# A relation-wise graph convolution with residual layer norm: another order of its products and sums, and one short block summed transposed

## The chip, the cores and the metric

The kernel runs on one core of a Trainium2 chip. The metric is the device time of one call in microseconds (us), the median of several runs. A separate execution under the hardware profiler gives the page and the trace.

## What is computed

```python
h_self = input @ W_self.T + b_self
H_all = jnp.einsum('rod,nd->rno', W_rel, input) + b_rel[:, None, :]
msg_to_heads = H_all[rel, tails]
msg_to_tails = H_all[rel + R, heads]
agg = jax.ops.segment_sum(msg_to_heads, heads, num_segments=N) + jax.ops.segment_sum(msg_to_tails, tails, num_segments=N)
return jax.nn.relu(h_self + agg)
...
x = _layernorm(x + _L0_gnn_ref(...), axis=-1)
```

There are N = 625 nodes with D = 512 features, R = 8 relations and 20,625 edges (heads, tails, relation). Each of the 16 weight matrices (8 relations, 2 directions) is 512x512, all in float32.

## The kernel before

**Tiles.** The 625 nodes are 5 blocks of 128 rows (NB = 5); the last block, number 4, holds only 113 (LASTP). Sums over edges are made by matrix products: for each relation a 625x625 matrix A counts the edges between a pair of nodes, and the kernel adds A^T H and A H' for the two directions, H and H' being the transformed features. PSUM banks 0 to 4 hold the five blocks of the result in float32 throughout; a bank is 128 rows by 512 features. Every float32 operand is split in a high and a low float16 part, and A holds small whole numbers, so that each product with H is done twice, once with either part.

**Stages.** (1) The self term: 60 products into banks 0 to 4 (L1193, L1200), which VectorE (DVE) moves to `acc` with the bias (`take_self`). (2) The seeded groups, 50 of them, n = 0 to 49: each makes one block of H of one of the first ten weight matrices with 12 products of 512 columns (`h_products`, L1172); between them TensorE (PE) sorts the edges (`ranks`, `move`). ScalarE (ACT) seeds banks with the bias (`seed`), clears room in the one-hots (`take_room`) and takes the high part of H; DVE the low part. (3) Relations 0 to 7. `relation` walks 20 steps s. Steps 0 to 9 add A^T H, two steps per block (6 products, then 4), steps 10 to 19 add A H' in the same way: 100 products of 512 columns in all, L1332. Relation 7 is `last_relation` (L1356): block after block in the order ENDS, the last of them in two halves, and behind each block its layer norm.

**Between the products of a relation** stand two kinds of other work, put there by the table P2, one entry per step. `("a", j)`, in the text a0 to a4, is one block of the A of the next relation: six one-hot products of 210 columns (`unit_products`, L1213). Its one-hots come from DVE (`one_hots`: L1014 once and L1019 six times), made two blocks ahead; ACT moves it to SBUF (`unit_out`, L697 and L699), and SP transposes it by DMA (L406). PE waits on `t_in[hb]` before it uses transposed block hb. `("h", j)`, h0 to h7, is one of the eight steps that make a further H with seven products of half matrices where eight would be needed, plus h0, which makes the short block in full (12 products of 512 columns; h1 to h7 have 12 of 256, L1308). It is done in relations 1 to 6. DVE takes each step out of the one bank that they share (`take_step`, L956 and L959), and PE waits for that before the next step. ACT and GpSimd (POOL) then split the taken blocks (`late_high` L684, `late_low` L491), POOL forms sums and differences of weight quarters (`w_sums`, L522) and of x (`x_sums`, L511), and low parts of these and of the weights (`low_t` L529, `low_w` L497). Step h0 waits for all four `low_w` of its weights.

**Order.** Nothing is scheduled by a tool: each engine runs its own hand-written list, and semaphores join them. DVE walks the same table P2 as PE. POOL's list per relation is `relation` of `pool`: four `w_sums`, `late_low` 0, four `low_t`, `late_low` 1, then `low_w` and `late_low` in turn. In relation 0 there are no h steps; there ACT and DVE split the four sums of x (`x_sum_high`, `x_sum_low`), each pair waiting for the one before.

## Time and profile before

| | us |
|---|---|
| median of 3 runs (447.06 to 447.82) | 447.73 |
| the profiled execution's own time | 447.21 |
| its span, first to last instruction | 445.5 |
| PE busy | 427.6 (96%) |
| DVE busy | 314.7 (71%) |
| POOL busy | 224.5 (50%) |
| ACT busy | 212.4 (48%) |

The profile counts an engine busy while an instruction of it runs. The granted TensorE clock is 1.000 of full over the whole span. A product of PE overlaps the next, so that a row of a timeline with a count has a length that goes on a little into the next row; the difference between two starts is what a group costs. The bracket behind a row tells how long the engine was idle before it and what released it.

### The profile page before, as it was taken

The numbers are of one execution on the slowest core, as the hardware profiler recorded it, in microseconds if no ns is written. First come the engines' busy times: TensorE is split into PE (matmuls) and PEld (weight loads), VectorE is DVE, ScalarE is ACT, GpSimd is POOL, SyncE is SP. The second block draws the span as 40 slices with busy tenths as digits, with TensorE's granted clock in tenths as the row PEclk, the third lists the DMA queues.
The fourth block names the chain that finished last, engine by engine and source line by source line (L and its number), as shares of the span: only waits on it lengthen the run. The fifth ranks groups of instructions, "written<-read, shape, count | busy, mean of one in ns | idle before, by whom it ended". The sixth has DMA issues, their size and how long they took to land.

```text
span 445.5 us, 8774 instructions
## 1 busy us (share of the span) xinstructions
PE 427.6 (96%) x2510; PEld 238.2 (53%) x2510; DVE 314.7 (71%) x706; ACT 212.4 (48%) x453; POOL 224.5 (50%) x209
## 2 busy tenths in 40 slices
PE   8999999999999999989989998998999899899995
PEld 5445555545555544546645664664566466466544
DVE  4998888988898985986577566648655774763144
ACT  6477676777776465324323512521352342144433
POOL 4156666676661002927169248627825943772500
PEclk9999999999999999999999999999999999999999
DMA  8833333143313326123121311312130140911011
GB/s 281 295 55 109 100 116 84 60 116 100 115 31 123 104 52 140 30 56 110 31 46 24 110 29 38 109 29 53 23 115 15 40 124 16 156 29 29 16 46 72
DMA packets 38037, 35.96 MB, mean 81 GB/s; under 512 B 30335, under 2 KB 30716, under 8 KB 35950
## 3 DMA queue, kind: packets, MB, share of 16 engines
q1 hardware_dynamic: 32942, 30.66, 26.7%
q10 hardware_dynamic: 2592, 4.72, 3.6%
q0 software_dynamic: 2464, 0.11, 0.5%
q8 instruction: 18, 0.29, 0.3%
q14 instruction: 21, 0.17, 0.1%
HBM read 27.54 MB, written 1.38 MB: 65 GB/s over the span
## 4 chain that ended last, share of the span: by engine, by line
PE 83%; DVE 8%; issue 4%; POOL 2%; ACT 2%; DVEq 1%; POOLq 0%; ACTq 0%
PE bank L1172 29%; PE bank L1332 24%; PE bank L1308 14%; DVE oh L1019 5%; PE bank L1356 5%; PE bank L1213 4%; PE bank L1193 2%; POOL whl L497 2%; PE bank L1236 2%; PE bank L1244 1%; PE bank L1182 1%; PE bank L1200 1%; DVE t L959 1%; ACT Hb L684 1%; DVE oh L1014 1%
## 5 line engine op out<-in xcount | busy, mean ns | idle before, releaser
L1332 PE MATMUL bank<-Hb 128*128 (+1 forms) x700 | 164.8, 379 | 0.0
L1172 PE MATMUL bank<-whl,XT 128*128 128x512 f16 x600 | 141.8, 379 | 0.0
L1332 PEld LDWEIGHTS bank<-Hb 128*128 128x128 f16 x700 | 68.1, 98 | 65.2
L565 POOL DMA_INDIRECT table<-code_i,table_at x76 | 75.6, 995 | 43.9 <-issue 43.9
L1019 DVE TENSOR_SCALAR oh<-iota,edges 128x210 f16<-128x210 f16 x240 | 87.2, 433 | 0.0
L1172 PEld LDWEIGHTS bank<-whl,XT 128*128 128x128 f16 x600 | 56.5, 97 | 55.4
L491 POOL TENSOR_TENSOR Hb<-t,Hb 128x512 f32 (+1 forms) x30 | 34.7, 1157 | 99.2 <-ACT Hb L684 99.2
L1014 DVE TENSOR_TENSOR oh<-iota,edges 128x768 f16<-128x768 f16 x40 | 50.6, 1266 | 39.0 <-PE bank L1213 38.9
L684 ACT ACTIVATE Hb<-t 128x512 f32 (+1 forms) x30 | 18.9, 630 | 116.3 <-DVE t L956 60.0
L1077 DVE TENSOR_TENSOR Hb<-bank,Hb 128x512 f16<-128x512 f32 x50 | 34.5, 691 | 14.3 <-ACT Hb L755 14.0
L755 ACT ACTIVATE Hb<-bank 128x512 f16<-128x512 f32 x50 | 29.8, 597 | 30.4 <-PE bank L1172 30.4
L1308 PE MATMUL bank<-whl,XT 128*128 128x256 f16 (+1 forms) x216 | 34.3, 309 | 9.2 <-POOL whl L497 8.5
L497 POOL TENSOR_TENSOR whl<-wf,whl 128x512 f16<-128x512 f32 x28 | 39.3, 1409 | 1.9 <-ACT whl L661 1.9
L731 ACT ACTIVATE Hb<-bank 1x240 f16<-1x240 f32 x82 | 28.7, 351 | 14.2 <-PE bank L1236 14.2
L697 ACT ACTIVATE Hb<-bank 128x420 f16<-128x420 f32 x40 | 20.8, 519 | 28.3 <-PE bank L1213 27.6
L522 POOL TENSOR_TENSOR wf<-wf 128x512 f32<-128x512 f32 x24 | 31.4, 1309 | 4.3 <-POOL wf L522 3.2
L1308 PEld LDWEIGHTS bank<-whl,XT 128*128 128x128 f16 x216 | 20.6, 98 | 23.5 <-issue 11.0
L529 POOL TENSOR_TENSOR Hb<-wf,Hb 128x512 f16<-128x512 f32 x24 | 31.3, 1334 | 0.0
L714 ACT ACTIVATE bank<-bias 128x512 f32<-128x512 f32 x50 | 28.9, 578 | 3.4 <-DVE acc L893 3.4
L1213 PE MATMUL bank<-oh 128*128 128x210 f16 x240 | 28.5, 254 | 1.5 <-ACT Hb L699 0.9
L1213 PEld LDWEIGHTS bank<-oh 128*128 128x128 f16 x240 | 22.3, 98 | 11.4 <-ACT Hb L699 1.4
L871 DVE SCALAR_TENSOR_TENSOR whl<-wf,whl 128x512 f16<-128x512 f32 x40 | 27.3, 688 | 0.9 <-ACT whl L601 0.8
(112 smaller groups left out, 449.5 us busy)
## 6 DMA issues: line engine op xcount, KB each, us to landing
wf<-in_w_dram SPq DMA_DIRECT2D x16, 1024.0 KB, 4.9
bias<-in_b_dram ACTq DMA_DIRECT2D x17, 256.0 KB, 3.3
table<-code_i,table_at POOLq DMA_INDIRECT x76
wf<-in_w_dram SPq DMA_DIRECT2D x2, 512.0 KB, 7.4
acc<-in_xt_dram SPq DMA_DIRECT2D x1, 1024.0 KB, 5.7
...
```

The lines of the kernel that those rows point to most:

```text
L491: nc.gpsimd.tensor_tensor(low, late_t(odd, i), high, ALU.subtract).then_inc(late_lo, 1)
L497: nc.gpsimd.tensor_tensor(whl[:, slot, 1, k * D:(k + 1) * D], wf[:, slot, k * D:(k + 1) * D], whl[:, slot, 0, k * D:(k + 1) * D], ALU.subt ...
L522: nc.gpsimd.tensor_tensor(w_q(odd, name), w_q(odd, a), w_q(odd, b), ALU.subtract).then_inc(t_sum, 1)
L529: nc.gpsimd.tensor_tensor(t_part(name, 1), w_q(odd, name), t_part(name, 0), ALU.subtract)\
L565: pool.indirect_dma_start(table, bass.IndirectOffsetOnAxis(table_at[:, j // STREAMS:j // STREAMS + 1], 0), code[:, j:j + 1], None, bounds_ ...
L1014: v.tensor_tensor(ohh[:, par, :, :], iota1[:, 0:P].unsqueeze(1).to_broadcast([P, T, P]), edges[:, 0, ds(u_local * T, T)].unsqueeze(2).to_b ...
L1019: last = v.tensor_scalar(oht[:, par, j, :], iota1[:, 0:TW], edges[:, 1, ds(c, 1)], None, ALU.is_equal)
L1077: v.tensor_tensor(Hb[:, n // NB, n % NB, 1, :], bank[n % NB][:, :], Hb[:, n // NB, n % NB, 0, :], ALU.subtract).then_inc(h_t, 1)
L1172: last = nc.tensor.matmul(dest[:, :], XT[:, k, xh, m * P:(m + 1) * P], whl[:, wslot, wh, k * D:(k + 1) * D], start=(k, xh, wh) == mm[0] an ...
L1213: last = nc.tensor.matmul(b_a[ts // 2][:, ts % 2 * TW:(ts % 2 + 1) * TW], ohh[:, up, j, :], oht[:, up, j, :], start=j % CAP_T == 0, stop=j ...
L1308: last = nc.tensor.matmul(dest, x_part, w_part, start=j in FIRST_STEPS and (m, kk, xh, wh) == (0, 0, 0, 0), stop=False, skip_group_check=True)
L1332: last = nc.tensor.matmul(bank[nb][:, :], lhs[:, kb, nb * P:(nb + 1) * P], Hb[:, ds(slots[d], 1), kb, hl, :].rearrange("p a d -> p (a d)") ...
```

## The change

1. The short block (4, named SHORT) is summed transposed. Bank 4 holds four squares of 128 features by 113 nodes. One product with A stationary and 512 columns of H moving becomes four, each with 128 features of H stationary and 113 columns of A moving (`short_product`; in the self term `short_self`, with 128 columns). In relations 0 to 6 the steps of block 4 (8, 9, 18, 19) hold no products any more; its 40 products per direction go one or two at a time behind the products of blocks 1 to 3. In relation 7 its 80 stand in a row behind block 0; ACT then copies the bank to `acc`, and PE turns it back with four float32 transposes behind block 1. `take_self` adds the bias of the short block per partition in four pieces, from a column copy of the bias that a further DMA brings.
2. PE's loop over relations 1 to 4 is written out, with constant addresses.
3. Orders: P2; POOL does all four `low_w` before `late_low` 2 to 4, and in relation 0 before `x_sums`; the four splits of the sums of x all stand at the last block of relation 0; at n = 0 ACT clears room 2 before it takes H, and starts the bias load after that; ACT moves A's block 4 out before it copies back `acc` 4; ENDS becomes 0, 1, 4, 2, 3. Since the transposed block 4 of A is wanted from step 2 on, PE waits there for `t_in[4]`, not at step 8.

PE in relation 6, from h0 to h1 (bank5 holds the h steps, bank1 the sums of block 1). Before:

```order
L1283 ISA [waits w_lp]
L1308 MATMUL bank5<-whl,XT 128x512 [waits g_step]
L1308 MATMUL bank5<-whl,XT 128x512 x11
L1332 MATMUL bank1<-Hb 128x512 [waits t_in1]
L1332 MATMUL bank1<-Hb 128x512 x9
```

Now, down to the fifth of the ten products of bank1; the other five go on in the same way:

```order
L1329 REGISTER_ALU [waits w_lp]
L1354 MATMUL bank5<-whl,XT 128x512 [waits g_step]
L1354 MATMUL bank5<-whl,XT 128x512 x11
L1392 MATMUL bank1<-Hb 128x512 [waits t_in1,t_in4]
L1361 MATMUL bank4<-Hb 128x113 x2
L1392 MATMUL bank1<-Hb 128x512
L1361 MATMUL bank4<-Hb 128x113
L1392 MATMUL bank1<-Hb 128x512
L1361 MATMUL bank4<-Hb 128x113
L1392 MATMUL bank1<-Hb 128x512
L1361 MATMUL bank4<-Hb 128x113 x2
```

Fifteen short products have come in between h0 and h1, and the wait for block 4 has moved ahead of them.

POOL at the end of a relation (here the last it serves), from `late_low` 1 on (Hb<-t is `late_low`, whl<-wf is `low_w`). Before:

```order
L491 TENSOR_TENSOR Hb<-t,Hb 128x2x256 [waits late_hi]
L495 REGISTER_ALU
L497 TENSOR_TENSOR whl<-wf,whl 128x512 [waits w_hi]
L488 REGISTER_ALU
L491 TENSOR_TENSOR Hb<-t,Hb 128x2x256 [waits late_hi]
L495 REGISTER_ALU
L497 TENSOR_TENSOR whl<-wf,whl 128x512 [waits w_hi]
L488 REGISTER_ALU
L491 TENSOR_TENSOR Hb<-t,Hb 128x2x256 [waits late_hi]
```

Now:

```order
L505 TENSOR_TENSOR Hb<-t,Hb 128x2x256 [waits late_hi]
L509 REGISTER_ALU
L511 TENSOR_TENSOR whl<-wf,whl 128x512 [waits w_hi]
L509 REGISTER_ALU
L511 TENSOR_TENSOR whl<-wf,whl 128x512 [waits w_hi]
L509 REGISTER_ALU
L511 TENSOR_TENSOR whl<-wf,whl 128x512 [waits w_hi]
L509 REGISTER_ALU
L511 TENSOR_TENSOR whl<-wf,whl 128x512 [waits w_hi]
L502 REGISTER_ALU
L505 TENSOR_TENSOR Hb<-t,Hb 128x2x256 [waits late_hi]
```

The `low_w` have moved ahead of `late_low` 2 to 4, which wait for steps taken late in the relation.

PE in the last relation (bank6 takes the transposes). Now:

```order
L1418 MATMUL bank0<-Hb 128x512 [waits a_ev]
L1418 MATMUL bank0<-Hb 128x512 x9
L1361 MATMUL bank4<-Hb 128x113 [waits t_in4]
L1361 MATMUL bank4<-Hb 128x113 x79
L1418 MATMUL bank1<-Hb 128x512 [waits t_in1]
L1418 MATMUL bank1<-Hb 128x512 x19
L1431 MATMUL bank6<-identity,acc 113x128 [waits identity_done,acc_ev]
L1431 MATMUL bank6<-identity,acc 113x128 x3
L1418 MATMUL bank2<-Hb 128x512 [waits t_in2]
```

Before, the 20 products of bank4 stood where the 80 stand now, and there were no transposes.

The diff, cut to its core:

```diff
-ENDS = [0, NB - 1] + list(range(1, NB - 1))
+SHORT = NB - 1
+ENDS = [0, 1, SHORT] + list(range(2, NB - 1))
...
-P2 = [("a", 0), ("h", 0), None, ("h", 1), ("a", 1), None, ("h", 2), None, ("h", 3), ("a", 2), ("h", 4), None,
-      ("a", 3), ("h", 5), None, ("h", 6), ("a", 4), None, ("h", 7), None]
+P2 = [("a", 0), ("h", 0), None, ("h", 1), ("a", 1), ("h", 2), None, ("h", 3), None, None, ("a", 2), ("h", 4), None,
+      ("h", 5), ("a", 3), ("h", 6), ("a", 4), ("h", 7), None, None]
...
                 for i in range(4):
                     low_t(rnd, k, odd, i)
                 late_low(rnd, k, odd, 1)
-                for i in range(2, 2 + KD):
-                    low_w(rnd, k * 2 + (odd + 1), 1 - odd, i - 2)
-                    if i < NB:
-                        late_low(rnd, k, odd, i)
+                for i in range(KD):
+                    low_w(rnd, k * 2 + (odd + 1), 1 - odd, i)
+                for i in range(2, NB):
+                    late_low(rnd, k, odd, i)
             second = key[:, :].rearrange("p (a c) -> p c a", c=STREAMS)[:, 1, :]
...
                 pool.wait_ge(table_in, (rnd + 1) * (SCATTERED * STREAMS * 16))
                 gate(pool)
                 pool.dma_start(scattered[:, :], table_rows).then_inc(scattered_in, 16)
-                x_sums(rnd)
                 for k in range(KD):
                     low_w(rnd, 0, 0, k)
+                x_sums(rnd)
                 with pool.Fori(0, 2) as k:
                     for odd in range(2):
                         relation(rnd, k, odd)
...
-                        load_bias(rnd, 1)
+                    if n == 0:
+                        take_room(2)
-                    if 2 * n + 2 < PAIRS:
+                    if n == 0:
+                        load_bias(rnd, 1)
+                    elif 2 * n + 2 < PAIRS:
+                unit_out(rnd * UPR + NB - 1, NB - 1, 0)
-                unit_out(rnd * UPR + NB - 1, NB - 1, 0)
...
-                    for i in ((), (), (0,), (1,), (2, 3))[j]:
+                    for i in range(4) if j == NB - 1 else ():
...
                 act.wait_ge(g_step, made_at(rnd, 2, 1, WS, WS + 1))
                 act.wait_ge(half_mm, rnd + 1)
                 nc.scalar.activation(b_h2[:, 0:HALF], bank[LAST][:, HALF:D], ACT.Copy).then_inc(half_in, 1)
+                act.wait_ge(short_mm, rnd + 1)
+                nc.scalar.activation(acc[:, SHORT, :], bank[SHORT][:, :], ACT.Copy).then_inc(acc_ev, 1)
                 for m in ENDS[:-1]:
                     rows = P if m < NB - 1 else LASTP
                     root(m)
...
             def take_self(m):
                 dve.wait_ge(h_mm, m + 1)
+                if m == SHORT:
+                    dve.wait_ge(bself_t_in, 16)
+                    step(v.tensor_scalar(bself_t[:, :], bself_t[:, :], H_SCALE, None, ALU.mult))
+                    for c in range(KD):
+                        rows = slice(c * P, (c + 1) * P)
+                        last = v.tensor_scalar(acc[:, m, rows], bank[m][:, rows], bself_t[:, c:c + 1], None, ALU.add)
+                    last.then_inc(h_t, 1)
+                    return
                 v.scalar_tensor_tensor(acc[:, m, :], bself, H_SCALE, bank[m][:, :], ALU.mult, ALU.add)\
                     .then_inc(h_t, 1)
...
                 nc.tensor.matmul(b_warm[:, 0:P], zeros[:, 0:P], zeros[:, 0:P], start=True, stop=True)
+            def short_self(k, xh, wh):
+                for c in range(KD):
+                    last = nc.tensor.matmul(bank[SHORT][:, c * P:(c + 1) * P],
+                                            whl[:, 1, wh, k * D + c * P:k * D + (c + 1) * P],
+                                            XT[:, k, xh, SHORT * P:NP], start=(k, xh, wh, c) == (0, 0, 0, 0),
+                                            stop=(k, xh, wh, c) == (KD - 1, 1, 0, KD - 1), skip_group_check=True)
+                return last
             for k in range(KD - 1):
                 for low, (xh, wh) in enumerate(((0, 0), (0, 1), (1, 0)) if k == 0 else ((0, 0), (1, 0), (0, 1))):
...
+                def short_product(lhs, slot, kb, hl, c, stop=False):
+                    return nc.tensor.matmul(bank[SHORT][:, c * P:c * P + LASTP],
+                                            Hb[:, slot, kb, hl, c * P:(c + 1) * P],
+                                            lhs[:, kb, SHORT * P:N], start=False, stop=stop,
+                                            skip_group_check=True)
...
                             pe.wait_ge(late_lo, made_at(rnd, made, 1, NB, NB + 2))
                         d, nb = s // 10, s % 10 // 2
                         lhs = (AT, A)[d][par]
-                        if d == 0 and s % 2 == 0:
+                        if s % 10 == 2:
+                            short = iter([(kb, hl, c) for kb in range(NB) for hl in range(2) for c in range(KD)])
+                            if d == 0:
+                                if first:
+                                    pe.wait_ge(acc_in, rnd * NB + NB)
+                                pe.wait_ge(t_in[SHORT], rnd * (R * 16) + i * 16 + 16)
+                        if d == 0 and s % 2 == 0 and nb != SHORT:
                             if first:
                                 pe.wait_ge(acc_in, rnd * NB + nb + 1)
                             pe.wait_ge(t_in[nb], rnd * (R * 16) + i * 16 + 16)
-                        for kb in ((0, 1, 2), (3, 4))[s % 2]:
+                        for kb in ((0, 1, 2), (3, 4))[s % 2] if nb != SHORT else ():
                             for hl in range(2):
                                 last = nc.tensor.matmul(
                                     bank[nb][:, :], lhs[:, kb, nb * P:(nb + 1) * P],
-                                    Hb[:, ds(slots[d], 1), kb, hl, :].rearrange("p a d -> p (a d)"),
-                                    start=False, stop=False, skip_group_check=True)
+                                    Hb[:, slots[d], kb, hl, :], start=False, stop=False, skip_group_check=True)
+                                if nb:
+                                    for of in islice(short, 1 + (hl == kb % 2)):
+                                        short_product(lhs, slots[d], *of)
                         if last_h and s == 10 + LAST * 2 + 1:
                             last.then_inc(half_mm, 1)
                         if what == "a":
...
                         last.then_inc(out_mm, 1)
                     for nb in ENDS:
+                        if nb == SHORT:
+                            pe.wait_ge(identity_done, 1)
+                            pe.wait_ge(acc_ev, rnd * NB + 2)
+                            gate(pe)
+                            for c in range(KD):
+                                last = nc.tensor.transpose(b_a[0][0:LASTP, c * P:(c + 1) * P],
+                                                           acc[:, SHORT, c * P:c * P + LASTP], identity[:, :])
+                            last.then_inc(out_mm, 1)
+                            continue
                         pe.wait_ge(t_in[nb], rnd * (R * 16) + i * 16 + 16)
                         if nb != LAST:
                             products(nb, bank[nb][:, :], 0, D)
+                        if nb == 0:
+                            pe.wait_ge(t_in[SHORT], rnd * (R * 16) + i * 16 + 16)
+                            for d in range(2):
+                                for kb in range(NB):
+                                    for hl in range(2):
+                                        for c in range(KD):
+                                            last = short_product((AT, A)[d][par], slots[d], kb, hl, c,
+                                                                 (d, kb, hl, c) == (1, NB - 1, 1, KD - 1))
+                            last.then_inc(short_mm, 1)
                     pe.wait_ge(half_in, rnd + 1)
                     products(LAST, bank[LAST][:, 0:HALF], 0, HALF)
                     products(LAST, b_h2[:, 0:HALF], HALF, D)
...
-                with pe.Fori(0, 2) as k:
+                for k in range(2):
```

## Rows read from the trace of the kernel before

**Rows 1.** The page, busy us of each engine, share of span, instructions.

```profile
PE 427.6 (96%) x2510; PEld 238.2 (53%) x2510; DVE 314.7 (71%) x706; ACT 212.4 (48%) x453; POOL 224.5 (50%) x209
```

**Rows 2.** The waits: engine, line, releaser; us in total, times, longest.

```profile
PE bank L1308 <- POOL whl L497: 8.5, 5, 1.8
```

**Rows 3.** The timeline of PE over one relation; start, us, instructions, idle before.

```profile
268.07 0.71 PE L1213 MATMUL bank<-oh 128*128 128x210 f16 x6
268.62 1.02 PE L1332 MATMUL bank<-Hb 128*128 x4
271.49 2.76 PE L1308 MATMUL bank<-whl,XT 128*128 128x512 f16 x12 [1.84 <-POOL whl L497]
274.08 2.32 PE L1332 MATMUL bank<-Hb 128*128 x10
276.24 1.47 PE L1308 MATMUL bank<-whl,XT 128*128 128x256 f16 x12
277.55 1.46 PE L1332 MATMUL bank<-Hb 128*128 x6
...
309.59 2.76 PE L1308 MATMUL bank<-whl,XT 128*128 128x512 f16 x12 [1.81 <-POOL whl L497]
```

**Rows 4.** The timeline of PE, runs of products of 120 columns, and their followers.

```profile
30.61 0.27 PE L1244 MATMUL bank<-Hb,oh 126*128 126x120 f16 x2
30.72 1.46 PE L1172 MATMUL bank<-whl,XT 128*128 128x512 f16 x6
...
144.06 0.44 PE L1244 MATMUL bank<-Hb,oh 126*128 126x120 f16 x5
144.34 7.93 PE L1172 MATMUL bank<-whl,XT 128*128 128x512 f16 x36
```

**Rows 5.** Grouped instructions of PE: weight loads.

```profile
L1332 PEld LDWEIGHTS bank<-Hb 128*128 128x128 f16 x700 | 68.1, 98 | 65.2
```

**Rows 6.** The timeline of PE and of ACT at the start.

```profile
23.38 0.27 PE L1236 MATMUL bank<-Hb,before_m 126*128 126x240 f16 x1 [0.72 <-ACT Hb L731]
...
22.91 0.34 ACT L731 ACTIVATE Hb<-bank 1x240 f16<-1x240 f32 x1
```

**Rows 7.** The timeline of PE, of SP and of DVE around relation 0.

```profile
167.55 0.72 PE L1213 MATMUL bank<-oh 128*128 128x210 f16 x6 [0.88 <-ACT Hb L699]
...
167.58 1.20 SPq L406 DMA_TRANSPOSE Hb<-Hb  x1
...
163.83 1.19 DVE L1019 TENSOR_SCALAR oh<-iota,edges 128x210 f16<-128x210 f16 x6
...
179.81 5.91 DVE L1019 TENSOR_SCALAR oh<-iota,edges 128x210 f16<-128x210 f16 x6
...
196.40 0.69 DVE L937 SCALAR_TENSOR_TENSOR acc<-acc 128x512 f16<-128x512 f32 x1 [0.70 <-ACT acc L670]
...
199.72 1.49 PE L1308 MATMUL bank<-whl,XT 128*128 128x256 f16 x12 [0.72 <-DVE t L956]
```

**Rows 8.** The DMA issues, KB each, median us to landing.

```profile
Hb<-Hb SPq DMA_TRANSPOSE x40, 2.6
```

**Rows 9.** The timeline of DVE and of POOL where a relation begins.

```profile
268.95 1.32 DVE L1014 TENSOR_TENSOR oh<-iota,edges 128x768 f16<-128x768 f16 x1 [1.69 <-PE bank L1213]
270.20 4.24 DVE L1019 TENSOR_SCALAR oh<-iota,edges 128x210 f16<-128x210 f16 x6
274.63 0.69 DVE L956 SCALAR_TENSOR_TENSOR t<-bias,bank 128x512 f32<-128x512 f32 x1 [0.20 <-issue]
...
271.46 1.27 POOL L522 TENSOR_TENSOR wf<-wf 128x512 f32<-128x512 f32 x1 [0.18 <-POOL whl L497]
```

**Rows 10.** The timeline of PE, of POOL and of DVE in the last relation.

```profile
418.67 21.89 PE L1356 MATMUL bank<-Hb 128*128 128x512 f16 x120
...
419.63 1.16 POOL L491 TENSOR_TENSOR Hb<-t,Hb 128x512 f16<-128x512 f32 x1 [3.04 <-ACT Hb L684]
...
436.30 0.69 DVE L1121 SCALAR_TENSOR_TENSOR Hb<-bank,Hb 128x512 f32<-128x512 f32 x1 [1.84 <-PE bank L1356]
```

29 lines of the change are left out of this document (25 added, 4 removed).

## The prediction

> **What bounds the kernel now.** I read the page first: PE is busy for 427.6 us of 445.5, DVE for 314.7 [rows 1]. So PE sets the time, and what counts is the columns it streams, what one product costs beyond its columns, and the few places where it stands. The waits by engine come next. Behind one cause PE stands far longer than behind any other: h0, the first h step of relations 2 to 6, waits for POOL's last `low_w`, 8.5 us in five waits [rows 2]. The timeline of PE then gives the pace. From the start of h0 to the ten products behind it are 2.59 us for 12 products of 512 columns, 216 ns each; the ten take 2.16 us, h1's twelve of 256 columns 1.31, one block of A 0.55 (268.07 to 268.62). Relation by relation h0 starts 38.1 us apart (271.49 and 309.59), 1.8 of which are that wait [rows 3]. Outside the waits PE runs without a break.
>
> **The short products.** A relation loses 20 products of 512 columns, 20 x 0.216 = 4.31 us, and gains 80 of 113. The nearest rows are runs of 120 columns: two take 0.11 us from start to the follower's start, five take 0.28, so 55 to 56 ns each, whether another short one or a long one follows [rows 4]. A straight line through 216 ns for 512 columns and 109 for 256 [rows 3] would give 120 columns 52.5 ns and 113 columns 49.7. I take 54.5: 80 x 54.5 ns = 4.36 us, +0.05 per relation, +0.4 over eight. The self term has 48 of 128 columns for 12 of 512: 2.62 us for 2.59, nothing. Bounds: at 49.7 ns, 688 short products cost 3.3 us less than at 54.5; at 56 ns they cost 1.0 more; unhidden weight loads are a rival. The gain in columns (452 for 512) is thus eaten by what each product costs beyond them.
>
> **The five waits.** POOL's last `low_w` stands behind `late_low` 4, which follows h7; now all four stand ahead of `late_low` 2. In ACT's list their high parts come behind the moves of a1 and a2, and from a2 to the next h0 PE has over 15 us, so they end well before it. All 8.5 us go. Next in line behind h0 is DVE's taking of h7. h7 has moved to step 17, and 18 and 19 are empty: from a4's end PE has s17 (0.92), h7 (1.31), s0 (1.29), a0 (0.55), s1 (0.86), 4.9 us until h0. DVE in that time makes one-hots (1.32 + 1.19 us [rows 7, 9], and some 0.8 more for one POOL instruction beside them) and takes h7 (0.69), done after about 4.0. So h0 doesn't wait.
>
> **What comes late instead.** DVE's one-hots depend on POOL: six comparisons took 1.19 us with POOL idle, 4.24 beside `w_sums`, 5.91 beside the long run of relation 0 [rows 7, 9]. Before, the one-hots behind a0 began 2.5 us ahead of h0 (268.95 to 271.49), as PE stood there for 1.84; now a0 ends 0.86 ahead of h0, and they begin 0.5 ahead. From their start to the end of `take_step` 0 are 6.4 us (268.95 to 275.32) [rows 9], so it ends 5.9 after h0's start; h1 is due after 2.59 + 2.16 + 15 x 0.0545 = 5.57. That is a wait of 0.3, and by the same way of counting 0.2 more at h3, whose predecessor is taken behind a1's one-hots while `low_t` runs. I take 0.5 for each of relations 2 to 6: +2.5. Bounds: 0, and 1.7 more per relation if the comparisons go at 5.91.
>
> **From relation 0 to 1.** The four splits of the sums of x now all stand at a4. One pair of ACT and DVE has a round of 1.37 us (0.63 on ACT, 0.69 on DVE, handing over) [rows 7]. Two pairs stood at a4 before, so take 0 of relation 1 comes 2.7 us later. Before, h1 waited 0.9 for it (199.72) [rows 7]. PE fills 0.8 of the 2.7 with the short products that have moved between h0 and h1, and DVE gains some 0.5, as POOL's `w_sums` no longer hit all of its one-hots. Net +1.4 (bounds 0 and +2.7). At the start of relation 0, A's block 4 leaves 0.85 us earlier, since ACT moves it before `acc` 4 (a0 stood for 0.88 [rows 7]); against that, step 2 now waits for its transposition: issued at 167.58 before [rows 7], now near 166.7, landing 2.6 later [rows 8], at 169.3, where PE arrives at 168.1. Together 0.35 late, ahead of a relation whose end DVE sets; I count it in the 1.4.
>
> **The start.** PE stood for 0.72 us ahead of the third rank product, 0.9 with the 0.16 that a row's length runs into the next; ACT cleared room 2 only at 22.91 [rows 6], behind a bias load that waits for all of `take_self`. Now it clears it before it takes H and issues that load, some 1.2 us earlier: -0.9. The four-piece `take_self` of the short block adds some 0.5 us on DVE beside this, which the same slack hides; without it the gain would be 0.4. POOL builds the identity while it waits for DVE's key.
>
> **The end.** The second direction of block 0 in the last relation needs the last `late_low` (POOL, 419.63 to 420.79). The relation began at 418.67, h7 had ended 0.86 before, ahead of step 19, and the first direction's ten products go on until 420.83: the chain of 3.0 us behind h7 was just hidden [rows 10]. Step 19 is empty now, so PE stands 0.9. The four float32 transposes are in no row. From below they cost four short products, 0.2; from above four products of 512 columns with four unhidden weight loads of 98 ns each [rows 5], 4 x 0.61 = 2.4. I take the row of 512 columns, as a float32 operand is four times the work of its 128 columns: 4 x 0.216 = 0.9. The norm of the short block now comes right behind block 1's. DVE was idle for 1.84 of the 4.31 us between two blocks [rows 10], so a norm takes 2.5, and three fit into the 9.6 from block 1's last product to the kernel's; the tail behind PE stays. Without that fit it would cost 1 us or so.
>
> The Trainium skill, "TensorE: Matmul & The Clock Gate", "Part 4: PE-mode transpose", gives about 275 ns for a bfloat16 128x128 transpose in a kernel; four would be 1.1 us by that page, an estimate, in place of 0.9. No row here has one.
>
> **Sum.** +0.4 (short products) - 8.5 (waits on POOL) + 2.5 (waits on DVE) + 1.4 (relation 0 to 1) - 0.9 (start) + 0.9 + 0.9 (end) = -3.3 us. Made against the profiled execution's 447.21 it gives 443.9; the median, 447.73, is 0.5 above that execution, so the sum stands at 443.9 to 444.4. I say 444.1. The loop written out gains nothing: inside it ten products took 2.16 us, as outside.
>
> **Rivals.**
> A. *No new waits.* If POOL's reordered list leaves DVE's one-hots alone, the 2.5 and 1.4 fall away: 440.2. For it: DVE is busy 71% only [rows 1], the new waits are 0.3 us on chains of 6, and `low_w` has left the end of the relation. Against it: h1 and h0's one-hots have moved 2 us closer to each other. 0.20.
> B. *DVE takes the place of POOL.* Place: h1 of relations 2 to 6, behind a0's one-hots beside `w_sums`. If the comparisons go at 5.91 us, not 4.24 [rows 7, 9], each relation loses 1.7 more, 8.4 in all: 452.5. It decides from 0.7 us more per relation than my 0.5; then the kernel is slower. For it: `late_low` 4 and `w_sums` now run back to back just there. Against it: 5.91 is one row, the usual one is 4.24. 0.15.
> C. *A short product is paced by its weight load.* The load lasts 98 ns [rows 5]; if a short product in front can't hide it, each of the 688 costs 98: +30, 474. It decides from 60 ns each, where 688 x 5.3 ns eats the gain. Against it: runs of five at 56 ns [rows 4]; for it: no row shows more than five in a row, and the last relation has 80. 0.07.
> The Trainium skill has a rule of this kind: the same page, "Back-to-back issue gap", says that a stream of loads and products of 128 columns sustains about 81 ns each. By it the sum would be 18 us higher, some 462; runs of five here disagree.
> D. *The change doesn't move the wait.* If h0 then waits for `take_step` 7 as long as it did for `low_w`, nothing is gained, and the other terms leave 450 or so. The 4.9 against 4.0 us above speaks against it. 0.03.
>
> **How the numbers follow.** My forecast, 444.1 with a range of its own of 441.5 to 446.8, has 0.55. A has 0.20, B 0.15 (its milder half, about 0.07, ends near no change), C 0.07, D 0.03. The range for 8 in 10 leaves out C, D, the far part of B and the far end of cheap short products with A: 439.5 to 449.0. What can be told from no change is 0.2%, 0.9 us. Faster by more than that: nearly all of the forecast and all of A, 0.71. Within: the top of the forecast and the mild part of B, 0.09. Slower: the rest, 0.20.
>
> **What would show it.** (1) No wait of h0 on `low_w`; h0 to h0 near 36.8 us (38.1 - 1.8 + 0.5), not 38.1. (2) Rows of 113 columns from start to follower at 50 to 56 ns; the 80 in a row in 4.0 to 4.5 us. Over 60 ns would be C. (3) PE waiting for DVE at h1, 0.1 to 0.6 us per relation; 1.5 or more would be B, none A. (4) h1 of relation 1 some 2.5 us later than 199.72, less the 0.9 of the start. (5) No wait at the third rank product. (6) A wait near 0.9 in the last relation's block 0, and 0.5 to 1.5 us from block 1's last product to block 2's first. A wait of over 2 us at step 2 of relation 0 would be a miss of its own.

## The result, and the profile after

| | before | after |
|---|---|---|
| median of 20 runs each, us | 447.66 (447.06 to 448.54) | 446.46 (446.10 to 447.61) |
| span of the profiled execution, us | 445.5 | 444.6 |
| mean granted TensorE clock | 1.000 | 0.997 |

The ratio is 0.9975, 95% interval 0.9968 to 0.9982: 1.2 us faster, where 3.3 were forecast. The time lies in the range (439.5 to 449.0) and the sign is right, but one term of the sum was three times too small, and cheaper short products hid part of it. The 0.997 of the clock lies at the end, where PE has little left to do: from 430.0 to 444.6 the granted clock is 0.92, before that 1.00.

The page of the kernel after, busy time by engine (before: [rows 1]), and two of its costliest groups (line, engine, operation, count, busy us and mean ns, idle before):

```profile
PE 427.0 (96%) x3030; PEld 257.0 (58%) x3030; DVE 329.0 (74%) x710; ACT 211.5 (48%) x453; POOL 221.4 (50%) x211
...
L1049 DVE TENSOR_SCALAR oh<-iota,edges 128x210 f16<-128x210 f16 x240 | 102.9, 498 | 0.0
...
L1361 PE MATMUL bank<-Hb 128*128 128x113 f16 x640 | 93.8, 213 | 0.0
```

PE is as busy as before, with 520 more products. DVE is busy for 14 us longer though it does only four operations more: its 240 comparisons of 210 columns alone went from 87.2 us (433 ns each, on the page of before) to 102.9 (498 ns). That is the first sign of where the gain went. The waits of PE by releaser (us in total, times, longest):

```profile
PE bank L1354 <- DVE t L986: 5.3, 8, 2.2
PE bank L1354 <- DVE acc L989: 3.5, 6, 0.6
PE bank L1392 <- DMA Hb<-Hb: 1.4, 1, 1.4
...
PE bank L1418 <- POOL Hb L505: 0.8, 1, 0.8
```

The 8.5 us of h0 on POOL [rows 2] are gone. In their place h steps wait for DVE, 8.8 us in 14 waits; before, there was one such wait, of 0.7. The h steps of one relation (h4, h6 and h7 left out) in the timeline of PE (start, us, instructions, idle before and releaser; before: [rows 3]):

```profile
269.85 2.75 PE L1354 MATMUL bank<-whl,XT 128*128 128x512 f16 x12
276.13 1.49 PE L1354 MATMUL bank<-whl,XT 128*128 128x256 f16 x12 [0.62 <-DVE t L986]
280.91 1.47 PE L1354 MATMUL bank<-whl,XT 128*128 128x256 f16 x12
285.21 1.47 PE L1354 MATMUL bank<-Hb,acc 128*128 128x256 f16 x12 [0.17 <-DVE t L986]
...
294.21 1.48 PE L1354 MATMUL bank<-Hb,XT 128*128 128x256 f16 x12 [0.61 <-DVE acc L989]
...
307.53 2.75 PE L1354 MATMUL bank<-whl,XT 128*128 128x512 f16 x12
```

h0 no longer waits, and it comes every 37.68 us (269.85 to 307.53), not 38.1. But h1, h3 and h5 wait. (In relations 5 and 6 h1 and h5 wait for 0.5 each and h3 for nothing; relation 5 takes 37.14.) A bracket tells a little less than a wait costs, since the modelled end of the product ahead of it runs on: h0 to h1 is 6.28 us here and 5.50 where nothing waits (below), so that bracket of 0.62 costs 0.78.

By stretches, from the starts in the two timelines, the 0.9 us of the spans come from these:

| stretch | before | after | difference |
|---|---|---|---|
| to the first product of relation 0 | 165.22 | 164.50 | -0.72 |
| to h1 of relation 1 | 34.50 | 36.28 | +1.78 |
| to h0 of relation 2 | 33.66 | 31.39 | -2.27 |
| to h0 of relation 6, four relations | 151.85 | 150.16 | -1.69 |
| to the last relation | 33.44 | 34.42 | +0.98 |
| to the end | 26.83 | 27.85 | +1.02 |

A wait for POOL stood ahead of h0 at the end of the third row and of each of the four relations in the fourth; the fifth row has none, and so shows the waits for DVE, less only what the short products save. Who is late at h1 can be read from the timelines of DVE and POOL beside it (before: [rows 9]):

```profile
269.32 0.96 DVE L1044 TENSOR_TENSOR oh<-iota,edges 128x768 f16<-128x768 f16 x1 [0.54 <-PE bank L1259]
270.19 5.29 DVE L1049 TENSOR_SCALAR oh<-iota,edges 128x210 f16<-128x210 f16 x6
275.40 0.67 DVE L986 SCALAR_TENSOR_TENSOR t<-bias,bank 128x512 f32<-128x512 f32 x1
...
288.69 1.85 DVE L1044 TENSOR_TENSOR oh<-iota,edges 128x768 f16<-128x768 f16 x1 [1.28 <-PE bank L1259]
290.47 3.02 DVE L1049 TENSOR_SCALAR oh<-iota,edges 128x210 f16<-128x210 f16 x6
293.41 0.68 DVE L989 TENSOR_TENSOR acc<-bank,early 128x512 f32<-128x512 f32 x1
...
269.82 1.46 POOL L505 TENSOR_TENSOR Hb<-t,Hb 128x512 f32 x1 [3.57 <-ACT Hb L698]
271.25 1.26 POOL L536 TENSOR_TENSOR wf<-wf 128x512 f32<-128x512 f32 x1
...
287.46 2.27 POOL L511 TENSOR_TENSOR whl<-wf,whl 128x512 f16<-128x512 f32 x2 [0.28 <-ACT whl L675]
290.87 2.36 POOL L511 TENSOR_TENSOR whl<-wf,whl 128x512 f16<-128x512 f32 x2 [1.13 <-ACT whl L675]
```

h0's sums are there at 272.4, but DVE is in a0's comparisons until 275.4, which run beside `late_low` 4 and then `w_sums` (L536, four in a row). Only then does it take h0 (L986). At 288.69 the same happens again with a2's, now beside the `low_w` (L511) that the change has moved there: the take of h4 begins at 293.41, and h5 at 294.21.

### The profile page after: what moved, and what is told of

The parts are those of the page before. It is cut to its first block, busy times and chain, and to the rows that moved or that the text cites. A ratio compares the mean times of both kernels' runs of the same rounds, so it can differ in the third digit from the quotient of the medians.

```text
span 444.6 us, 9743 instructions
## 1 busy us (share of the span) xinstructions
PE 427.0 (96%) x3030; PEld 257.0 (58%) x3030; DVE 329.0 (74%) x710; ACT 211.5 (48%) x453; POOL 221.4 (50%) x211
## 3 DMA queue, kind: packets, MB, share of 16 engines
HBM read 27.54 MB, written 1.38 MB: 65 GB/s over the span
## 4 chain that ended last, share of the span: by engine, by line
PE 77%; DVE 14%; issue 6%; DVEq 1%; ACT 1%; DMA 1%; POOL 0%; ACTq 0%; POOLq 0%; SPq 0%
PE bank L1203 29%; PE bank L1392 17%; PE bank L1354 11%; DVE oh L1049 11%; PE bank L1361 5%; PE bank L1259 4%; PE bank L1418 3%; PE bank L1282 2%; PE bank L1236 2%; PE bank L1290 1%; PE bank L1213 1%; DVE acc L989 1%; DVE t L986 1%; DVE oh L1044 1%; PE bank L1219 1%
## 5 line engine op out<-in xcount | busy, mean ns | idle before, releaser
L1392 PE MATMUL bank<-Hb 128*128 128x512 f16 x560 | 160.2, 379 | 1.4 <-DMA Hb<-Hb 1.4
L1049 DVE TENSOR_SCALAR oh<-iota,edges 128x210 f16<-128x210 f16 x240 | 102.9, 498 | 0.0
L1361 PE MATMUL bank<-Hb 128*128 128x113 f16 x640 | 93.8, 213 | 0.0
L505 POOL TENSOR_TENSOR Hb<-t,Hb 128x512 f32 (+1 forms) x30 | 36.9, 1230 | 96.3 <-ACT Hb L698 96.2
L1044 DVE TENSOR_TENSOR oh<-iota,edges 128x768 f16<-128x768 f16 x40 | 49.9, 1247 | 38.1 <-PE bank L1259 38.1
L1392 PEld LDWEIGHTS bank<-Hb 128*128 128x128 f16 x560 | 53.9, 98 | 33.2 <-issue 1.9
L1361 PEld LDWEIGHTS bank<-Hb 128*128 128x128 f16 x640 | 58.8, 98 | 22.9
L511 POOL TENSOR_TENSOR whl<-wf,whl 128x512 f16<-128x512 f32 x28 | 32.3, 1173 | 44.5 <-ACT whl L675 44.5
L536 POOL TENSOR_TENSOR wf<-wf 128x512 f32<-128x512 f32 x24 | 31.0, 1291 | 3.2 <-POOL wf L536 3.2
```

Of the source, the lines that this page charges most:

```text
L505: nc.gpsimd.tensor_tensor(low, late_t(odd, i), high, ALU.subtract).then_inc(late_lo, 1)
L511: nc.gpsimd.tensor_tensor(whl[:, slot, 1, k * D:(k + 1) * D], wf[:, slot, k * D:(k + 1) * D], whl[:, slot, 0, k * D:(k + 1) * D], ALU.subt ...
L1044: v.tensor_tensor(ohh[:, par, :, :], iota1[:, 0:P].unsqueeze(1).to_broadcast([P, T, P]), edges[:, 0, ds(u_local * T, T)].unsqueeze(2).to_b ...
L1049: last = v.tensor_scalar(oht[:, par, j, :], iota1[:, 0:TW], edges[:, 1, ds(c, 1)], None, ALU.is_equal)
L1361: return nc.tensor.matmul(bank[SHORT][:, c * P:c * P + LASTP], Hb[:, slot, kb, hl, c * P:(c + 1) * P], lhs[:, kb, SHORT * P:N], start=Fals ...
L1392: last = nc.tensor.matmul(bank[nb][:, :], lhs[:, kb, nb * P:(nb + 1) * P], Hb[:, slots[d], kb, hl, :], start=False, stop=False, skip_group ...
```

## The experiments

Twelve kernels were run, each beside the kernel before on the same chip. In the table, "h0 to h0" is the distance of two h0 in the middle relations (a median), and the ratio is to the kernel before.

| run | time, us | ratio, 95% interval | h0 to h0 | clock |
|---|---|---|---|---|
| before | 447.6 | | 38.1 | 1.000 |
| after | 446.46 | 0.9975 [0.9968, 0.9982] | 37.68 | 0.997 |
| before, GpSimd's order changed | 442.27 | 0.988 [0.9864, 0.9897] | 37.06 | 0.998 |
| after, GpSimd's order back | 462.39 | 1.033 [1.0313, 1.0347] | 40.85 | 0.977 |
| after, takes ahead of the comparisons | 449.32 | 1.0038 [1.0023, 1.0052] | 37.37 | 0.992 |
| transposed block alone | 460.27 | 1.0285 [1.0248, 1.0323] | 40.69 | 0.984 |
| orders alone | 450.99 | 1.007 [1.0053, 1.0087] | 38.93 | 1.000 |
| after, comparisons halved | 436.77 | 0.9752 [0.9736, 0.9768] | 35.78 | 0.998 |
| after, relation pattern back | 443.53 | 0.9898 [0.9867, 0.9929] | 36.93 | 0.993 |
| after, POOL's sums left out | 435.0 | 0.9712 [0.9696, 0.9728] | 35.77 | 0.999 |
| halved, block summed as before | 437.52 | 0.977 [0.9753, 0.9786] | 36.27 | 0.997 |
| halved, two waits hidden | 433.98 | 0.9698 [0.9682, 0.9714] | 35.77 | 0.998 |
| and x sums spread again | 432.83 | 0.9667 [0.9651, 0.9683] | 35.77 | 0.998 |
| after, GpSimd's order back, extra products | 453.83 | 1.0143 [1.0125, 1.0161] | 39.09 | 0.999 |

**First batch: which part does what.** My theory at this point: GpSimd's order alone takes the waits of h0 away, and the relation pattern with the comparisons makes the new ones. The first run changes only GpSimd's order in the kernel before:

```diff
-                for i in range(2, 2 + KD):
-                    low_w(rnd, k * 2 + (odd + 1), 1 - odd, i - 2)
-                    if i < NB:
-                        late_low(rnd, k, odd, i)
+                for i in range(KD):
+                    low_w(rnd, k * 2 + (odd + 1), 1 - odd, i)
+                for i in range(2, NB):
+                    late_low(rnd, k, odd, i)
```

> The kernel before with one edit: POOL does all four low_w ahead of late_low 2 to 4. Theory (the wait changes hands): h0's waits on POOL go (five of 1.97 us from start to start), but the one-hots behind a0 now begin nearer to h0 and run beside w_sums, so h1 waits some 1.1 us for DVE in each relation; h0 to h0 near 37.4 us, about 444 us in all. Rival (DVE has slack, its new waits in the changed kernel come from the new places of the work on PE): all of the wait is gained, h0 to h0 near 36.2, about 438.5 us.

It gave 442.27 us, between the two: four moved lines are worth 5.4 us, over four times the whole change. In the timeline of PE h0 waits for nothing and h1 for 0.49:

```profile
268.96 2.75 PE L1308 MATMUL bank<-whl,XT 128*128 128x512 f16 x12
274.37 1.48 PE L1308 MATMUL bank<-whl,XT 128*128 128x256 f16 x12 [0.49 <-DVE t L956]
```

The second run is the reverse, the kernel after with GpSimd's four lines as they were before:

> The changed kernel with POOL's old order of low_w and late_low in a relation. Theory: h5's wait on DVE (0.8 us per relation) goes, as low_w no longer runs beside a2's one-hots; h0 waits for low_w again, 1.3 to 2 us; about 448 us. Rival (places on PE cause DVE's waits): h1, h3 and h5 wait as before and h0's wait comes on top, about 454 us.

462.39 us, slower than both theories said. The third has the transposed block with all orders as before (pattern, GpSimd, x sums, ScalarE):

> The changed kernel with all old orders (P2, POOL, ACT, sums of x), only the transposed short block, the written-out loop and ENDS stay. Theory: a relation's products cost 0.3 us less, but step 19's products have moved ahead of h7, and from h7 to the next h0 POOL's chain sets the time, so a relation gets 0.3 to 0.6 us longer; with the transposes and the wait for the last late_low about 449.5 us. Rival (columns count): eight times 0.3 us are gained, about 445.5 us.

460.27 us, again far slower than both. In both, PE stands longer ahead of h0, and then something else follows. The timeline of PE around one h0 and the windows of it (stretch, length, busy us and count of PE, its weight loads, DVE, ACT and POOL, granted clock, DMA share, GB/s), from the kernel after with GpSimd's order back:

```profile
277.09 3.51 PE L1354 MATMUL bank<-whl,XT 128*128 128x512 f16 x8 [3.22 <-POOL whl L511]
...
284.28 1.47 PE L1354 MATMUL bank<-whl,XT 128*128 128x256 f16 x12
...
277.09:281.50 4.41, 4.41 (x13) 1.67 (x14) 1.39 (x2) 0.00 (x0) 3.83 (x4) 0.61 0.30 39
281.50:313.00 31.50, 31.50 (x265) 21.73 (x263) 17.37 (x32) 11.55 (x24) 13.64 (x12) 1.00 0.20 54
```

PE idled for 3.22 us, and in the next 4.4 us the granted clock is 0.61 of full: part of that stretch ran at 1.2 GHz, the lower of the two levels, and the rest at 2.4. From h0 to h1 are 7.19 us (277.09 to 284.28), 1.7 more than at the full clock, in each of five relations. (In this profiled execution it also fell once in relation 1, from 202 on.) In the run of the transposed block alone h0 waited for 2.38 to 2.75 us, and the clock fell behind four of the five; behind the h0 at 357.85, which had waited for 2.75, it stayed full, and h1 came 5.50 us later. My expectations had priced a wait at its own length and nothing behind it. That was tested last, below.

Why PE stands longer than before with GpSimd's old order (3.22 us against 1.84) can be read from the timelines. The chain of take, high part, low part and last `low_w` sets the time from h7 to the next h0: 7.40 us (269.69 to 277.09) against 6.89 before (264.60 to 271.49), as the take of h7 now stands behind comparisons that run beside GpSimd's work. And PE has 0.86 us less to do in that time: step 19 is empty, its four products have moved ahead of h7. Together that is the 1.4 us.

The fourth run of the batch puts the takes ahead of the comparisons on DVE (`h0, a0, h1, h2, a1, h3, h4, a2, h5, ...` instead of `a0, h0, h1, a1, ...`):

```diff
-                    for what, j in filter(None, P2):
+                    for what, j in (DVE_ORDER if single else filter(None, P2)):
```

> The changed kernel, with DVE's list alone reordered in relations 1 to 6: it takes h0 before it makes a0's one-hots, h2 before a1's, h4 before a2's. Theory (the waits are a matter of order behind slow one-hots, not of DVE's throughput): the waits at h1, h3 and h5 vanish, 8.6 us, and 1.9 of the 2.3 at h1 of relation 1; 436 to 438 us, h0 to h0 near 35.8 us. Rival (DVE with POOL beside it has no time to spare): the one-hots come late instead, PE waits for them at a2 or a3, and less than 2 us is gained.

449.32 us, a miss of over 11 us. The wait only moved on by one step, as the timeline of PE shows:

```profile
268.93 2.75 PE L1357 MATMUL bank<-whl,XT 128*128 128x512 f16 x12
274.43 1.47 PE L1357 MATMUL bank<-whl,XT 128*128 128x256 f16 x12
280.85 1.48 PE L1357 MATMUL bank<-whl,XT 128*128 128x256 f16 x12 [1.49 <-DVE early L989]
```

h1 is on time, 5.50 us behind h0. But a0's comparisons (0.95 and 6.07 us here) now stand between take 0 and take 1, and h2 waits 1.49. In relation 6 the same wait was 3.10 us, and the twelve products of 256 columns behind it took 2.74 us instead of 1.47, as the clock had fallen there too. So the order of whole units is the wrong grain: one unit's comparisons are longer than the time between two takes wherever GpSimd works beside them.

**Second batch: the cause of the waits.** The orders of the change (P2, GpSimd's, ScalarE's, the x sums), put into the kernel before, with the short block summed as there:

> The kernel before with every order of the change (relation pattern, GpSimd's order, ScalarE's and the x sums' places), its short block summed as before in the common row of 512-column products. Theory (the six thirds of the loss are VectorE waits that the orders make; the 113-column products cost 50 ns and by themselves save 0.34 us a relation, and the last relation pays 0.94 + 0.44 us for the new end): 446.5 + 2.4 - 1.4 = 447.5 us, with h1, h3 and h5 waiting on VectorE in each relation as in the changed kernel. Rival (the short products also bring the VectorE waits, as they shorten the gaps between h steps): waits at h1 under 0.3 us a relation and a time near 443.

450.99 us, 3.5 more than expected, and the waits at h1 and h3 are longer than in the kernel after (timeline of PE):

```profile
270.41 2.75 PE L1311 MATMUL bank<-whl,XT 128*128 128x512 f16 x12
276.42 1.48 PE L1311 MATMUL bank<-whl,XT 128*128 128x256 f16 x12 [1.10 <-DVE t L959]
...
285.58 1.48 PE L1311 MATMUL bank<-Hb,acc 128*128 128x256 f16 x12 [1.50 <-DVE t L959]
```

h0 to h0 is 38.93: the orders alone lose 3 us. Neither theory held in full. The short products between the others lengthen the stretches between h steps (blocks 1 to 3 carry the products of the fifth), which gives DVE time for its takes; I had the rival the wrong way round. And h5, which was to wait too, doesn't: a2's comparisons begin at 291.23 in this kernel, behind the first two `low_w` (287.75 to 290.02), and the six take 1.19 us. Next, one unit's comparisons halved, with the take between the halves:

```diff
+DVE_ORDER = [("a", 0, 0), ("h", 0, None), ("a", 0, 1), ("h", 1, None), ("a", 1, 0), ("h", 2, None), ("a", 1, 1),
+             ("h", 3, None), ("a", 2, 0), ("h", 4, None), ("a", 2, 1), ("h", 5, None), ("a", 3, 0), ("h", 6, None),
+             ("a", 3, 1), ("a", 4, 0), ("h", 7, None), ("a", 4, 1)]
...
-                for j in range(T):
+                for j in {None: range(T), 0: range(T // 2), 1: range(T // 2, T)}[part]:
```

> The changed kernel, but on VectorE each unit's seven comparisons are written as two parts, with the take of the h step in between (first the 768-column one and three of 210 columns, then the take, then the other three). Theory (h1, h3 and h5 wait because the take stands behind a whole unit's comparisons, 6.3 us beside GpSimd): no such wait is left, 5 x 1.8 to 1.9 us less, 437 to 438 us. Rival (the takes are late because VectorE as a whole is late, or another wait stands right behind, POOL's whl or late_lo): less than 3 us less, 444 or more, with the wait under another name.

436.77 us, as the theory said. DVE's timeline where the relation begins (its h0 starts at 267.21):

```profile
268.48 2.72 DVE L1054 TENSOR_SCALAR oh<-iota,edges 128x210 f16<-128x210 f16 x3
271.12 0.67 DVE L990 SCALAR_TENSOR_TENSOR t<-bias,bank 128x512 f32<-128x512 f32 x1
271.72 2.38 DVE L1054 TENSOR_SCALAR oh<-iota,edges 128x210 f16<-128x210 f16 x3
274.22 1.28 DVE L990 SCALAR_TENSOR_TENSOR early<-bias,bank 128x512 f32<-128x512 f32 x2
```

The comparisons are as slow as ever (5.10 us for six), but take 0 ends at 271.8, 4.6 us behind h0's start instead of 6.2, and no h step of relations 2 to 6 waits: 35.78 us from h0 to h0. The work is the same; DVE was never short of time, its takes stood in the wrong place. Then the old pattern in the kernel after:

```diff
-P2 = [("a", 0), ("h", 0), None, ("h", 1), ("a", 1), ("h", 2), None, ("h", 3), None, None, ("a", 2), ("h", 4), None,
-      ("h", 5), ("a", 3), ("h", 6), ("a", 4), ("h", 7), None, None]
+P2 = [("a", 0), ("h", 0), None, ("h", 1), ("a", 1), None, ("h", 2), None, ("h", 3), ("a", 2), ("h", 4), None,
+      ("a", 3), ("h", 5), None, ("h", 6), ("a", 4), None, ("h", 7), None]
```

> The changed kernel with the old relation pattern P2 (a0, h0, -, h1, a1, -, h2, -, h3, a2, h4, -, a3, h5, -, h6, a4, -, h7, -), all else as changed, GpSimd's new order too. Theory (the new pattern makes h3 and h5 and half of h1's wait; the order of low_w is what takes the 9.3 us of waits on GpSimd away): h1 alone waits, 0.5 to 0.7 us, period of a relation 37.1 - 0.34 = 36.7 us against 37.68, so about 441.8 us. Rival (the pattern is neutral and the waits on VectorE come with any order in which GpSimd's low_w stand beside the comparisons): 446 us.

443.53 us; h0 to h0 is 36.93, and h1 waits 0.63 and one more step 0.20. So the pattern costs 0.75 us a relation. The total is 1.7 us worse than expected, some of it in relation 1: h1 waits there for 1.96 us at 201.32, and the clock behind it is about half. The window from that start on (stretch, length, busy us and count of PE, granted clock, DMA share, GB/s):

```profile
201.30:204.50 3.20, 3.17 (x16) 0.52 0.12 24
```

The four runs of this kernel differ in just this: two have a mean clock of 0.993 and 0.994 and took 444.6 and 444.9 us, two 0.997 and 0.998 and took 442.5 and 442.3, close to the 441.8 expected. Last, GpSimd's sums nearly left out (4 of 256 columns in `w_sums`, shown here, and in `low_t` in the same way):

```diff
-                    nc.gpsimd.tensor_tensor(w_q(odd, name), w_q(odd, a), w_q(odd, b), ALU.subtract).then_inc(t_sum, 1)
+                    nc.gpsimd.tensor_tensor(w_q(odd, name)[:, :, 0:4], w_q(odd, a)[:, :, 0:4], w_q(odd, b)[:, :, 0:4], ALU.subtract).then_inc(t_sum, 1)
```

> The changed kernel, with GpSimd's w_sums and low_t doing 4 of 256 columns of each row (the rest of the sums is left out). Theory (the comparisons of unit 0 take 5.3 us instead of 2 or less because they run beside GpSimd's sums): the six comparisons fall under 3 us and h1 waits no more; 5 x 0.8 us and part of h3's less, about 442 us. Rival (the comparisons are slow by themselves, or by ScalarE's or DMA's traffic): mean and wait stay, 446 us.

435.0 us. The comparisons of a0 and a1 in DVE's timeline, and their group:

```profile
266.13 2.10 DVE L1049 TENSOR_SCALAR oh<-iota,edges 128x210 f16<-128x210 f16 x6
268.92 0.69 DVE L986 SCALAR_TENSOR_TENSOR t<-bias,bank 128x512 f32<-128x512 f32 x1 [0.69 <-PE bank L1354]
...
276.09 1.19 DVE L1049 TENSOR_SCALAR oh<-iota,edges 128x210 f16<-128x210 f16 x6
...
L1049 DVE TENSOR_SCALAR oh<-iota,edges 128x210 f16<-128x210 f16 x240 | 60.9, 325 | 0.0
```

Six comparisons fell from 5.29 us to 2.10 (0.9 of these still beside a `late_low`) and from 3.02 to 1.19. All waits of the middle relations went, h5's too, at which these sums do not run; the take of h4 stands behind a2's comparisons, which now meet no `low_w` (4.87 us with them, 2.16 here). I had expected 4.5 us of these 11.5. So it is shown that GpSimd's elementwise work slows DVE's comparisons, a0's by 4.4 times (5.29 us for six against 1.19 at rest).

The Trainium skill, "SBUF — State Buffer", section "SBUF: two separate sides", names a mechanism: VectorE and GpSimd share one pair of ports; between a GpSimd instruction and a VectorE instruction in a two-port mode, or with two operands in SBUF, it goes whole to whichever starts first, and the other waits until that instruction ends. The rows agree with this, though they show the slowing and not the ports: the six comparisons of a0 took 4.1 us longer than at rest while GpSimd worked for nearly all of their 5.29 us, on the end of a `late_low` and three of the `w_sums`.

**Third batch: what the rest is worth.** The halved comparisons with the short block in the common row, to price the transposed block where nothing waits:

> The kernel with every order of the change and the comparisons halved around the takes, but with its short block summed as before, in the common row of 512-column products. It prices the transposed block where nothing waits. Theory (113-column products cost 50 to 51 ns, 0.34 us a relation less than the old form over seven relations, 2.4 us in all; against them the changed kernel pays 1.38 us for block 4's transposed copy in relation 0, 0.94 us for late_lo and 0.44 us for four transposes): 436.8 + 2.4 - 2.8 = 436.4 us. Rival (the shorts also lengthen the stretches between h steps, and without them the takes are late even when halved): over 1 us of VectorE waits a relation, 441 us or more.

437.52 us against 436.77. So the transposed block by itself is worth 0.75 us as it stands: 0.5 us a relation (36.27 against 35.78), less the 1.38, 0.94 and 0.44 us that it costs at both ends. Of the 0.5, the short products' own price explains 0.27. Most of the rest is h3 in the kernel without the transposed block: it starts 3.65 to 3.68 us behind h2 in relations 2 to 4 (275.73 to 279.41 in one), where h2 and the ten products behind it take 3.47. The take of h2 ends at 279.13 there, when h3 is just due: even the halved comparisons leave no slack at that shorter distance. Then the two waits at the ends, hidden behind short products:

```diff
-                        if s % 10 == 2:
+                        if s % 10 == (4 if first and d == 0 else 2):
...
-                                if nb:
-                                    for of in islice(short, 1 + (hl == kb % 2)):
+                                if nb > (first and d == 0):
+                                    for of in islice(short, 2 if first and d == 0 else 1 + (hl == kb % 2)):
...
                             if d and nb == ENDS[0]:
+                                short_half(0)
                                 pe.wait_ge(late_lo, made_at(rnd, made_for(i), 1, NB, NB + 2))
```

> The changed kernel with halved comparisons, and two edits in which the short products cover the two waits that the transposed block brought: in relation 0 they begin one block later, two behind each long product, so that block 4's transposed copy is due 3.8 us later; in the last relation those of direction 0 stand between the two directions of block 0. Theory (both waits, 1.38 and 0.94 us, are covered by products that have all they need): 436.8 - 2.3 = 434.5 us. Rival (what they wait for is late anyhow, a_ev or late_lo behind it, or the short products wait themselves): 436 us or more.

433.98 us, 2.8 less; both waits are gone from its list. And on top the splits of the x sums as they were before the change:

```diff
-                    for i in range(4) if j == NB - 1 else ():
+                    for i in ((), (), (0,), (1,), (2, 3))[j]:
                         x_sum_high(rnd, i)
...
-                                for m in range(4) if j == NB - 1 else ():
+                                for m in ((), (), (0,), (1,), (2, 3))[j]:
```

> As the run with the two waits hidden, and the splits of the x sums stand again one behind unit 2, one behind unit 3 and two behind unit 4 of relation 0 on ScalarE and VectorE, GpSimd's order staying as changed. Theory (h1 of relation 1 waits 1.6 us, 1.8 with the pipeline's tail, because four rounds of 1.38 us stand ahead of the take): h1's wait falls under 0.3 us, 432.7 us. Rival (the sums' splits, now between the comparisons of relation 0, make those late and h0 or a later product waits): no gain, 434.5 us.

432.83 us: another 1.15 of the 1.8 expected. h1 of relation 1 no longer waits, but one block of A in relation 0 does. What is left of waits of PE:

```profile
PE bank L1219 <- DVE zeros L872: 1.3, 1, 1.3
PE bank L1265 <- DVE oh L1054: 0.2, 1, 0.2
```

This is the fastest of the versions that leave nothing out: 3.3% faster than before (ratio 0.9667), 13.6 us below the kernel after.

**Last: the clock.** If the fall of the clock is what makes GpSimd's old order so dear, work that PE does while it would idle should make the kernel faster. Eight products of 512 columns, overwritten by h0's first, ahead of the wait on `low_w` (the wait for the bank, `g_step`, has moved ahead of them):

```diff
+                    pe.wait_ge(g_step, made_at(rnd, k, odd, WS, j + 1))
                     if j == 0:
+                        for _ in range(8):
+                            nc.tensor.matmul(b_h2[:, :], XT[:, 0, 0, 0:P], XT[:, 0, 0, 0:D], start=True,
+                                             stop=False, skip_group_check=True)
                         pe.wait_ge(w_lp, rnd * (W_POOL * KD) + (k * (2 * KD) + (odd * KD + KD + 1)))
-                    pe.wait_ge(g_step, made_at(rnd, k, odd, WS, j + 1))
```

> The run with GpSimd's old order (462.39 us; PE idles 3.22 us ahead of each h0, and then the twelve 512-column products of h0 and what follows run at about half speed: h0 to h1 7.17 us instead of 5.50), with eight more products of 512 columns ahead of that wait, whose sums are overwritten by h0's first: 1.7 us of work added in what was idle time, in each of five relations. Theory (the granted clock falls because TensorE idled 3.2 us; with some 1.5 us of idling left it stays at its upper level): h0 to h1 5.5 us in each relation, the mean clock back to 0.99 or more, and 462.4 - 5 x 1.67 = 454 us, although work was added. Rival (the slow products have another cause, or the added work only shifts what waits): 462 us or more.

453.83 us, 8.6 less with 48 products more, as the theory said (eight of the 48 stand in relation 1, where h0 does not wait; h1 then waits that much less). The timeline of PE and the window behind h0's start:

```profile
270.62 1.89 PE L1330 MATMUL bank<-XT 128*128 128x512 f16 x8
273.93 2.76 PE L1357 MATMUL bank<-whl,XT 128*128 128x512 f16 x12 [1.42 <-POOL whl L511]
279.44 1.47 PE L1357 MATMUL bank<-whl,XT 128*128 128x256 f16 x12
...
275.00:280.00 5.00, 5.00 (x39) 2.92 (x38) 1.08 (x2) 0.93 (x2) 4.46 (x5) 1.00 0.03 6
```

h0 to h1 is 5.51 us, at the full clock, and h0 to h0 39.09 against 40.85: 1.76 us each, which is what the lower clock had cost.

## Why the prediction was right or wrong

| term | forecast | measured |
|---|---|---|
| short products | +0.4 | -2.2 |
| waits of h0 on POOL | -8.5 | -9.3 |
| waits on DVE, relations 2 to 6 | +2.5 | +8.4 |
| relation 0 to 1 | +1.4 | +1.8 |
| start | -0.9 | -0.7 |
| wait on `late_low` at the end | +0.9 | +0.9 |
| transposes | +0.9 | +0.4 |
| sum | -3.3 | -0.7 |

The measured terms give -0.7 (some overlap a little: the 1.8 has a relation's short products in it) for a difference of the spans of -0.9 and of the medians of -1.2. The +8.4 is the time from h0 of relation 2 to the last relation (232.17 to 416.75, 184.58 us) less the same stretch of the kernel with halved comparisons (231.44 to 407.62, 176.18 us); the -9.3 is 8.5 of brackets and five times 0.15 that a bracket leaves out.

**The step that failed** is "What comes late instead", the +2.5 us of waits on DVE. Its mechanism was right: the takes stand behind comparisons which GpSimd slows down. Its size was not, for two reasons. At h1 I kept the times of [rows 9], 5.68 us from the start of a0's comparisons to the take (268.95 to 274.63), although I had written that they would now start later against `w_sums`. It was 6.08 (269.32 to 275.40): the six of 210 columns went from 4.24 to 5.29, the one of 768 from 1.32 to 0.96. So take 0 ends 6.2 us behind h0 and not 5.9, h1 would be due after 5.50 and not 5.57, and it waits for 0.8 and not for 0.3. At h5 I forecast nothing: I had moved the `low_w` in GpSimd's list, and asked what that frees (h0), but not which comparisons they would now run beside. Those of a2 took 1.85 and 3.02 us, and h5 waits for 0.8; with GpSimd's order back the same six took 1.20 us, and h5 waited for nothing. h3, at 0.3, was nearly as forecast (0.2). Together 1.9 us a relation instead of 0.5 in relations 2 to 4, and 1.4 in 5 and 6, where h3 does not wait. That is beyond the 0.7 more at which rival B was to decide, but it is not B: B had 0.5 + 1.7 at h1 alone, with comparisons of 5.91 us, and at h1, where my own mark for B was 1.5, the wait is 0.8. More than half of what was missed lies at h5, which neither the forecast nor a rival names. The leave-out of the sums shows the slowing, and the halved comparisons show that it hurts only through the takes behind it.

**The short products** were within their bounds, at the far end. I took 54.5 ns from runs of five; the timeline of PE right behind h1 and in the last relation shows 50 to 51:

```profile
202.09 0.38 PE L1392 MATMUL bank<-Hb 128*128 128x512 f16 x1
202.31 0.26 PE L1361 MATMUL bank<-Hb 128*128 128x113 f16 x2
202.41 0.38 PE L1392 MATMUL bank<-Hb 128*128 128x512 f16 x1
...
422.02 4.16 PE L1361 MATMUL bank<-Hb 128*128 128x113 f16 x80
```

Two take 0.10 us (202.31 to 202.41), and 80 in a row 4.00 (422.02 to 426.02). The straight line through 512 and 256 columns, 49.7 ns, was the better reading: what a product costs beyond its columns is nearly nothing here. 80 x 50.5 ns is 4.04 us against 4.31, -0.27 a relation, -2.2 over eight. Rival C is out, with each weight load of 98 ns hidden even in the run of 80. (Its mark was a little off: the forecast gain of 3.3 us over 688 products is 4.8 ns each, so 59 ns and not 60.) The rule "Back-to-back issue gap" of the Trainium skill's "TensorE: Matmul & The Clock Gate", about 81 ns for 128 columns in a stream of loads and products, doesn't hold for these 113 columns; the measurement decides.

**h0's wait** went as said, and DVE's take of h7 was on time (rival D is out). But h0 to h0 is 37.68, not the 36.8 of point (1): 1.4 more for DVE, less 0.3 for the short products and some 0.2.

**Relation 0 to 1.** Point (4) put h1 of relation 1 at 1.6 us later; it is 1.06 later (200.78 against 199.72 [rows 7]). The waits of PE there:

```profile
168.93 0.38 PE L1392 MATMUL bank<-Hb 128*128 128x512 f16 x1 [1.39 <-DMA Hb<-Hb]
...
200.78 1.48 PE L1354 MATMUL bank<-whl,XT 128*128 128x256 f16 x12 [2.15 <-DVE t L986]
```

Step 2 waited 1.39 us for the transposition of block 4, as worked out, if 0.4 us earlier. From the first product of relation 0 on the stretch grew by 1.8 for a forecast of 1.4. The run with the x sums spread again confirms the cause.

**Start and end.** The third rank product runs at 22.67 without a wait, from 23.38 [rows 6]. The end shows the wait of the last relation in the timeline of PE, and the transposes:

```profile
416.75 2.32 PE L1418 MATMUL bank<-Hb 128*128 128x512 f16 x10
419.85 2.33 PE L1418 MATMUL bank<-Hb 128*128 128x512 f16 x10 [0.78 <-POOL Hb L505]
...
430.33 0.60 PE L1431 MATMUL bank<-identity,acc 128*113 128x128 f32 x4
```

Ten products take 2.16 us, so the second ten start 0.94 late (419.85 - 416.75 - 2.16), as forecast. The four transposes take 0.44 us until the next product, 110 ns each, where I took 216. A float32 operand did not cost four times here. "Part 4: PE-mode transpose" of the Trainium skill's "TensorE: Matmul & The Clock Gate" gives about 275 ns for a bfloat16 one; the trace agrees for the duration of one (272 ns), but one overlaps the next, so that their distance of 110 ns is what four cost, and four times the page's figure was the wrong way to add.
